# The closing scatter of a mixture-of-experts layer: how token indices are fetched and how the puts are shared out

## The edit

The token indices of a batch's ranks for one expert come by one call that loads several registers from adjacent elements of `tokrow`, placed ahead of the wait, without the runtime check of bounds. Batch 2 is now put by SP (ranks 0 to 2), ACT (3 to 5) and POOL (6 and 7). SP's own wait for landing moves from the end of an expert to ahead of the next expert's puts. ACT starts its own batch at `new_ready` 2 and waits for 3 before the shared batch.

```diff
--- before.py
+++ after.py
@@ -1479,22 +1479,27 @@
         w_in = s.sems("w_in0 w_in1")
         hid_ready, hb_ready, act_ready, o_ready, out_steps, same_ready, summed, new_ready = s.sems(
             "hid_ready hb_ready act_ready o_ready out_steps same_ready summed new_ready")
-        put_by_sp, put_by_act, put_by_pool, rest_by_act, rest_by_pool, passed = s.sems(
-            "put_by_sp put_by_act put_by_pool rest_by_act rest_by_pool passed")
+        put_by_sp, put_by_act, put_by_pool, rest_by_sp, rest_by_act, rest_by_pool = s.sems(
+            "put_by_sp put_by_act put_by_pool rest_by_sp rest_by_act rest_by_pool")
         block = s.block()
         xt = d["outflat"]
         MERGES = 4 + B * (3 + TOPK)
 
-        def put(eng, e, b, ranks, sem):
-
-            for k in ranks:
-                t = eng.value_load(tokrow[0:1, bass.ds(e * BK + (b * TOPK + k), 1)], min_val=0, max_val=TOK - 1)
+        def tokens(eng, e, b, ranks):
+
+            _, found = nc.values_load_multi_w_load_instructions(
+                tokrow[0:1, bass.ds(e * BK + (b * TOPK + ranks.start), len(ranks))], (eng.engine,), min_val=0,
+                max_val=TOK - 1, skip_runtime_bounds_check_because="an index of a token is under their count")
+            return found
+
+        def put(eng, e, b, ranks, found, sem):
+
+            for k, t in zip(ranks, found):
                 eng.dma_start(xt[:, b, bass.ds(t, 1)], new[:, b, k, bass.ds(e, 1)], allow_slow_non_contiguous=True
                               ).then_inc(sem, 16)
 
-
-
-        MINE = 5
+        SHARED = 2
+        SP_RANKS, ACT_RANKS, POOL_RANKS = range(0, 3), range(3, 6), range(6, TOPK)
 
         @block.sync
         def _(sp):
@@ -1540,10 +1545,26 @@
                 for half in range(2):
                     sp.wait_ge(o_ready, 2 * t + half - 1)
                     load2(t, half)
+            def scatter(e, first):
+
+                own = tokens(sp, e, 0, range(TOPK))
+                if not first:
+                    sp.wait_ge(put_by_sp, 16 * TOPK * e)
+                put(sp, e, 0, range(TOPK), own, put_by_sp)
+                rest = tokens(sp, e, SHARED, SP_RANKS)
+                if first:
+                    sp.wait_ge(new_ready, SHARED + 1)
+                else:
+                    sp.wait_ge(rest_by_sp, 16 * len(SP_RANKS) * e)
+                    sp.wait_ge(rest_by_act, 16 * len(ACT_RANKS) * e)
+                    sp.wait_ge(rest_by_pool, 16 * len(POOL_RANKS) * e)
+                put(sp, e, SHARED, SP_RANKS, rest, rest_by_sp)
             sp.wait_ge(new_ready, 1)
-            with sp.Fori(0, EXPERTS) as e:
-                put(sp, e, 0, range(TOPK), put_by_sp)
-                wait_alone(sp, put_by_sp, 16 * TOPK * (e + 1), passed)
+            scatter(0, True)
+            with sp.Fori(1, EXPERTS) as e:
+                scatter(e, False)
+            sp.wait_ge(put_by_sp, 16 * TOPK * EXPERTS)
+            sp.wait_ge(rest_by_sp, 16 * len(SP_RANKS) * EXPERTS)
 
         @block.tensor
         def _(pe):
@@ -1606,17 +1627,27 @@
             a(rstd[:], var[:], ACT.Exp, scale=-0.5).then_inc(rstd_ready, 1)
             act.wait_ge(hb_ready, 1)
             a(hh[:], hb[:], ACT.Gelu).then_inc(act_ready, 1)
-            act.wait_ge(new_ready, 3)
-            put(act, 0, 1, range(TOPK), put_by_act)
-            put(act, 0, 2, range(MINE), rest_by_act)
+            def scatter(e, first):
+
+                own = tokens(act, e, 1, range(TOPK))
+                if not first:
+                    act.wait_ge(put_by_act, 16 * TOPK * e)
+                put(act, e, 1, range(TOPK), own, put_by_act)
+                rest = tokens(act, e, SHARED, ACT_RANKS)
+                if first:
+                    act.wait_ge(new_ready, SHARED + 1)
+                else:
+                    act.wait_ge(rest_by_act, 16 * len(ACT_RANKS) * e)
+                    act.wait_ge(rest_by_sp, 16 * len(SP_RANKS) * e)
+                    act.wait_ge(rest_by_pool, 16 * len(POOL_RANKS) * e)
+                put(act, e, SHARED, ACT_RANKS, rest, rest_by_act)
+            act.wait_ge(rows_in, 32)
+            act.wait_ge(new_ready, 2)
+            scatter(0, True)
             with act.Fori(1, EXPERTS) as e:
-                act.wait_ge(put_by_act, 16 * TOPK * e)
-                put(act, e, 1, range(TOPK), put_by_act)
-                act.wait_ge(rest_by_act, 16 * MINE * e)
-                act.wait_ge(rest_by_pool, 16 * (TOPK - MINE) * e)
-                put(act, e, 2, range(MINE), rest_by_act)
+                scatter(e, False)
             act.wait_ge(put_by_act, 16 * TOPK * EXPERTS)
-            act.wait_ge(rest_by_act, 16 * MINE * EXPERTS)
+            act.wait_ge(rest_by_act, 16 * len(ACT_RANKS) * EXPERTS)
 
         @block.vector
         def _(dve):
@@ -1699,18 +1730,25 @@
                 for k in range(TOPK):
                     pool.indirect_dma_start(xg[:, b * TOPK + k], None, d["x3t"].rearrange("s t c -> (s t) c"),
                                             bass.IndirectOffsetOnAxis(ap=rowi[:, b, k:k + 1], axis=0)).then_inc(got, 16)
+            def scatter(e, first):
+
+                own = tokens(pool, e, 3, range(TOPK))
+                if not first:
+                    pool.wait_ge(put_by_pool, 16 * TOPK * e)
+                put(pool, e, 3, range(TOPK), own, put_by_pool)
+                rest = tokens(pool, e, SHARED, POOL_RANKS)
+                if not first:
+                    pool.wait_ge(rest_by_pool, 16 * len(POOL_RANKS) * e)
+                    pool.wait_ge(rest_by_sp, 16 * len(SP_RANKS) * e)
+                    pool.wait_ge(rest_by_act, 16 * len(ACT_RANKS) * e)
+                put(pool, e, SHARED, POOL_RANKS, rest, rest_by_pool)
             pool.wait_ge(rows_in, 32)
             pool.wait_ge(new_ready, B)
-            put(pool, 0, 3, range(TOPK), put_by_pool)
-            put(pool, 0, 2, range(MINE, TOPK), rest_by_pool)
+            scatter(0, True)
             with pool.Fori(1, EXPERTS) as e:
-                pool.wait_ge(put_by_pool, 16 * TOPK * e)
-                put(pool, e, 3, range(TOPK), put_by_pool)
-                pool.wait_ge(rest_by_pool, 16 * (TOPK - MINE) * e)
-                pool.wait_ge(rest_by_act, 16 * MINE * e)
-                put(pool, e, 2, range(MINE, TOPK), rest_by_pool)
+                scatter(e, False)
             pool.wait_ge(put_by_pool, 16 * TOPK * EXPERTS)
-            pool.wait_ge(rest_by_pool, 16 * (TOPK - MINE) * EXPERTS)
+            pool.wait_ge(rest_by_pool, 16 * len(POOL_RANKS) * EXPERTS)
 
 
 SCRATCH = {
```

## The computation

```python
def _L1_ffn_ref(x, gate_w, gate_b, weight1, weight2):
    B, S, D, E, H, O, K = (512, 2048, 128, 64, 512, 128, 8)
    Bn, Sn, Dn = x.shape                                  # here 4, 65536, 128
    logits = jnp.einsum('bsd,ed->bse', x, gate_w) + gate_b
    probs = jax.nn.softmax(logits, axis=1)
    vals, idx = jax.lax.top_k(probs.transpose(0, 2, 1), K)
    topv = vals.transpose(0, 2, 1)
    topi = idx.transpose(0, 2, 1)
    flat_idx = topi.reshape(Bn, K * E)
    gathered = jnp.take_along_axis(x, flat_idx[:, :, None], axis=1)
    ...
    weighted = jnp.einsum('beo,bke->bkeo', out, topv).reshape(Bn, K * E, O)
    outputs = jnp.zeros((Bn, Sn, O), dtype=x.dtype)
    outputs = outputs.at[jnp.arange(Bn)[:, None], flat_idx].add(weighted)
    return outputs

x = x + _L0_conv_ref(_ln_c(x), ...)          # linear attention on x of (4, 128, 256, 256)
t = _to_tokens(x)
t = t + _L0_ffn_ref(_ln_t(t), ...)           # a recurrence over tokens
x = _from_tokens(t, x)
x = x + _L1_conv_ref(_ln_c(x), ...)          # spectral gating at half resolution
t = _to_tokens(x)
t = t + _L1_ffn_ref(_ln_t(t), ...)           # experts: each picks 8 tokens of a batch
x = _from_tokens(t, x)
```

## Baseline

| | before |
|---|---|
| measured time, median of 3 | 13152.64 us (13149.92 to 13155.22) |
| span of the profiled execution | 13208.4 us |
| PE, DVE, ACT, POOL busy over the span | 72%, 71%, 49%, 45% |
| first put of SP, ACT, POOL | 12156.9, 12193.8, 12213.2 us |
| last put of SP, ACT, POOL | 12946.3, 13204.6, 13194.6 us |
| puts of SP, ACT, POOL | 512, 832, 704 |

### Its profile

The page is one execution under the profiler, slowest core; times in us unless marked ns, Lnnn a source line. Parts: engine busy times, 40 slices in busy tenths (PEclk is TensorE's granted clock), DMA queues, the critical chain, the costliest instruction groups (busy, mean ns, idle before and its releaser), DMA issues. The chain is left out here.

```text
span 13208.4 us, 139012 instructions
## 1 busy us (share of the span) xinstructions
PE 9445.3 (72%) x29618; PEld 5686.1 (43%) x29618; DVE 9316.4 (71%) x14284; ACT 6498.6 (49%) x10583; POOL 5908.4 (45%) x4758
## 2 busy tenths in 40 slices
PE   6877777778777775665665566898998999968000
PEld 3444444444444432222222225898994333327000
DVE  3988888889888878888888886345247999971000
ACT  2767667677676765555555452111115777750000
POOL 0666666566666634344334432011015767750333
PEclk8988888898898897888888788999999999985555
DMA  3455545545455443333333331101107888863110
GB/s 117 80 89 92 95 83 91 94 91 87 91 94 96 84 133 145 145 124 137 150 127 124 142 135 61 52 6 47 52 18 207 244 246 248 242 191 89 1 1 1
DMA packets 1453429, 1438.12 MB, mean 109 GB/s; under 512 B 256865, under 2 KB 1373473, under 8 KB 1423457
## 3 DMA queue, kind: packets, MB, share of 16 engines
q1 hardware_dynamic: 1309602, 1431.52, 39.9%
q10 hardware_dynamic: 119808, 0.48, 0.5%
q0 software_dynamic: 23552, 1.46, 0.2%
HBM read 692.40 MB, written 740.32 MB: 108 GB/s over the span
## 5 line engine op out<-in xcount | busy, mean ns | idle before, releaser
L767 PE MATMUL rn_pv<-rn_wy,g_VT 128*128 128x256 f32 x2160 | 1018.3, 646 | 896.0 <-ACT rn_wy L894 630.2
L944 POOL TENSOR_TENSOR rn_xr<-rn_xr,rn_xn 128x512 f32<-128x512 f32 x512 | 701.1, 1369 | 1877.2 <-DVE rn_xn L844 1877.2
L894 ACT ACTIVATE rn_wy<-rn_pv,g_bnss 128x256 f32<-128x256 f32 x1088 | 769.3, 719 | 1006.6 <-DVE rn_pv L824 1006.2
L408 POOL TENSOR_TENSOR ap_x_low<-ap_x,ap_x_high 128x512 fp32r<-128x512 f32 x512 | 657.6, 1284 | 1158.5 <-DVE ap_x_high L81 1157.3
L767 PEld LDWEIGHTS rn_pv<-rn_wy,g_VT 128*128 128x128 f32 x2160 | 513.2, 241 | 1398.7 <-ACT rn_wy L894 654.5
L81 DVE CAST ap_sq_high<-ap_sq 128x512 fp32r<-128x512 f32 x1024 | 882.3, 900 | 303.5 <-issue 295.9
L81 DVE CAST ap_x_high<-ap_x 128x512 fp32r<-128x512 f32 x1024 | 933.9, 912 | 10.5 <-DMA ap_x<-in_x 9.8
L824 DVE SCALAR_TENSOR_TENSOR rn_pv<-rn_wy,g_bnss,rn_pv 128x256 f32<-128x256 f32 x1088 | 729.1, 678 | 295.8 <-PE rn_pv L767 240.1
L1425 POOL TENSOR_TENSOR es_x<-es_rr,es_up 128x512 f32<-128x512 f32 x512 | 729.1, 1424 | 443.6 <-DVE es_up L1366 443.6
L396 POOL TENSOR_TENSOR ap_sq_low<-ap_sq,ap_sq_high 128x512 fp32r<-128x512 f32 x512 | 702.4, 1372 | 439.1 <-DVE ap_sq_high L81 438.7
L420 POOL TENSOR_TENSOR ap_x_low<-ap_x,ap_x_high 128x512 fp32r<-128x512 f32 x512 | 667.0, 1303 | 326.3 <-DVE ap_x_high L81 326.3
(11 more groups left out here) (239 smaller groups left out, 26622.1 us busy)
## 6 DMA issues: line engine op xcount, KB each, us to landing
rn_wy<-s_wxs SPq DMA_DIRECT2D x34, 4096.0 KB, 22.8
ap_x<-in_x SPq DMA_DIRECT2D x64, 2048.0 KB, 9.1
s_x1s<-ap_x SPq DMA_DIRECT2D x64, 2048.0 KB, 22.1
s_wxs<-ap_wx SPq DMA_DIRECT2D x64, 2048.0 KB, 16.7
rn_xr<-s_x1s SPq DMA_DIRECT2D x32, 4096.0 KB, 15.0
s_rs<-rn_xr SPq DMA_DIRECT2D x32, 4096.0 KB, 11.1
es_rr<-s_rs SPq DMA_DIRECT2D x64, 2048.0 KB, 19.8
out_dram<-es_x SPq DMA_DIRECT2D x64, 2048.0 KB, 14.1
```

Of the source, the lines that this page charges most:

```text
L408: nc.gpsimd.tensor_tensor(by_windows(x1_low, slot), tile_of(x1, slot), by_windows(x1_high, slot), ALU.subtract).then_inc(low1_ready, 1)
L767: mm(pv[i], g["VT"][:], rhs, start=True, stop=True).then_inc(product_ready[i], 1)
L894: a(wy[:, half, cols(i), k], pv[i], ACT.Sigmoid, bias=g["bnss"][:, 1:2]).then_inc(y_ready[i], 1)
L944: t(flat(xr, half)[:, c], flat(xr, half)[:, c], xn[:, u % 4], ALU.add).then_inc(r_ready, 1)
```

## Expected

ACT's own instruction stream was taken to bound the closing scatter; puts, loads, loop and landing gave 9.7 us an expert, ending at 12844 us against 13208 profiled, 364 us less. Predicted 12790 us, range 12680 to 12950.

## Measured

The edit saved 2.8% of the run time.

The changed kernel takes 12781.7 us (median of four runs, 12773.6 to 12787.2), the kernel before 13151.3 us beside it: a ratio of 0.972, 95% interval 0.9706 to 0.9733. That is 370 us less. The profiled execution of the changed kernel spans 12785.2 us. The profiled execution of before, at 13208.4 us, was 57 us longer than its measured time, all of it ahead of the scatter: POOL's first put stands at 12213.2 us there and at 12156.1 us here. So the traces are compared from POOL's first put to the end: 995 us before, 629 us after, 366 us less, which is the measured gain.

What follows compares the result with a forecast made beforehand.

Steps and rivals of the forecast that it cites:

- What bounds the kernel: In the closing scatter, ACT is bound by its own instruction stream: puts 1.15 us apart, only 0.35 us of it DMA issue.
- Cost of a put: In the scatter after the change, 0.55 to 0.7 us on ACT, 0.7 to 0.9 us on POOL; ten are 7 to 9.
- Cost of the multi-register load: Two loads an expert add 0.6 us if count doesn't matter, 2.8 us if each register costs 0.28 us.
- Landing: Puts land in 2.1 us typically, up to 5.1; shared puts and next load cover most, 0.5 us an expert allowed.
- The sum: An expert of the scatter costs 8 to 12 us, likeliest 9.7; from POOL's start at 12213 the end is 12844 us.
- loop, branch and waits: Per expert of the scatter, the forecast added about 0.4 us for loop and branch.
- The way to a slower kernel: Every expert exposes the longest landing, puts stay 1.15 us: 17.8 us an expert, about 13280 us; slower by over 0.2%: chance 0.03.

## Afterwards

### Why the prediction was right in its total and wrong in two of its terms

The main cause of the measured 370 us is that the load of the token index, with its check, left the put. Before, each of ACT's 832 puts cost 1.15 us, of which only 0.35 us was the DMA issue; the token load (0.28 us), its address (0.05), the bound (0.15) and the assertion (0.02), with four pauses of 0.03 us, were 0.62 us. The check's part of that (bound, assertion and their pauses) is 0.23 us by these rows and the load's 0.39 us; no run took off one without the other. With the loads batched and the old sharing of puts kept, the kernel took 12823.4 us where before took 13151.2 and the whole change 12781.5: all but the split is worth 328 us, the three-way split 42 us on top. Those 328 us also hold the smaller parts of the change (the loads ahead of the waits, ACT's earlier start, SP's later wait), which weren't run alone. The split by itself, with a checked load in each put, gave 112 us (13099.2 against 13211.3 us on another chip). The two gains, 328 and 112 us, don't add up to the 370 because the split takes two puts off ACT, and each of those is worth 1.15 us only as long as a put costs that. With the loads batched POOL is the last engine, and the split takes one put of 0.64 us off it, 41 us in 64 experts.

- **What bounds the kernel: right.** The prediction had ACT bound by its own instruction stream, with no landing on the path. The chain of waits over the old scatter has landings in 4.9% of it. The split alone, with a load in each put, confirmed it: POOL waited 17 us for its own landings in 888 us, and took 13.8 us an expert at 1.27 us a put.
- **Cost of a put: right in kind, too high.** 0.55 to 0.7 us were forecast on ACT and 0.7 to 0.9 us on POOL; 0.54 and 0.64 us were measured. The register operation of 0.15 us went along with the assertion, which the forecast had left open. Ten puts on POOL are 6.4 us, where 7 to 9 us stood in the sum. The 1.4 us from which the forecast worked for POOL was its old expert shared out over eleven puts, loop and stop with it; the put itself was 1.27 us.
- **Cost of the multi-register load: within its bounds.** The forecast had 0.6 us for two loads if the count doesn't matter and 2.8 us if it does. It doesn't: 0.55 us for eight registers on ACT, 0.57 us for eight and 0.52 us for two on POOL. But a load of several costs twice that of one (0.28 us), and one of three registers 0.7 us, so two were 1.1 to 1.3 us.
- **Landing: the step that failed.** The forecast took 2.1 us from the kernel before, held it to be mostly covered by the shared puts and the next load, and allowed 0.5 us. With puts twice as fast, landing doubled to 4.0 us, landings make up 49.6% of the new chain, and POOL waits 1.2 us an expert for its own puts. The forecast had added ten puts and a remainder of the landing; in most experts (POOL waits in 51 of 63) POOL's own batch now sets the time: eight puts (5.1 us), the stop (0.5 us) and the landing of the last of them (4.2 us, median) are the 9.8 us of an expert, and the shared puts and loads run beneath that landing. With half the elements in a put, at the same pace of experts, landing fell to 1.7 us, so the elements in flight lengthen it. With odd experts sent to a second array, so that nobody waits for the expert just before, the waits went and an expert took 9.25 us, at still longer landings.
- **A term that was missing: POOL's stop.** Once an expert POOL pauses between two puts of its own batch, 0.5 us in the mean in the changed kernel, for room among its descriptors. With a descriptor scratch of 3072 bytes in place of 2048, in the kernel with the loads alone, the pauses came every 16.5 puts and no longer every 11. They were there before too (0.36 us, ahead of the fourth put of each expert), inside the 1.4 us a put of the forecast, so the term is 0.1 us larger than what that already held; with the old sharing of puts it is 1.0 us. The Trainium skill, "DMA: Bandwidth & Descriptors", section "SWDGE vs HWDGE vs iDMA", tells that GpSimd's DMAs have their descriptors written by software into rings in SBUF, while SP's and ACT's are fed by hardware. By that, a stop for want of descriptors would be POOL's alone, and the trace agrees: in the changed kernel, from 12212 us on, none of ACT's or SP's DMA issues took over 0.39 us.
- **The sum: right because two errors cancelled.** 9.7 us an expert were forecast, 9.8 us came. POOL's ten puts were 1.6 us cheaper than the middle of their range, while exposed landings and stops were 1.2 us dearer than the 0.5 us allowed, and loop, branch and waits already met 0.7 us in place of 0.4. The closeness of the total, 12790 against 12781.7 us, is luck. (Its terms give 8.5 to 12.7 us an expert, not quite the 8 to 12 that were stated.)
- **The way to a slower kernel did not come.** It needed every expert to expose the longest landing (5.1 us) at the old 1.15 us a put. The landings did pass 5.1 us at times (up to 6.9 us), but puts got shorter by more than half, and about 3 us of the landing that POOL waits for still run beneath the shared puts and the loads.

What stays open: at the same scratch the stops come every 10 puts where POOL has ten an expert and every 11 where it has eleven, once an expert either way, which a plain count of puts in the scratch doesn't give; the scratch changes how rare they are, but it alone doesn't explain this figure. Why landings lengthen was shown only as far as the number of elements and the pace go. Nor was the changed kernel run with a larger scratch, nor with its loads behind the waits, so what the place of the loads is worth by itself wasn't measured. The changed kernel wasn't run on the chip of the kernels with half the elements and with a second array either, and those two ran once each; their times are set against it by the stretch from POOL's first put to the end.

### What to carry to other kernels

Where engines do nothing but issue small DMAs, price one issue from the sequencer's rows, not from the DMA row alone: here 0.62 of the 1.15 us of a put was fetching, bounding and asserting its index, and one load of several registers took that away at the price of two single loads. Then expect the landing to grow: a landing read at the old pace is a lower bound, so redo the sum with it doubled before you call it hidden. Judge the parts of a change against each other on one chip, since the same kernel stood at 0.9807 of the kernel before on one chip and at 0.9749 on another, some 76 us, where the smaller part was worth 42 us.

### What the runs showed of the hardware

- A load of registers from SBUF costs 0.28 us for one register and 0.52 to 0.57 us for two, five or eight; only three registers are dearer, 0.68 us on SP, 0.71 on ACT and 0.74 on POOL (medians).
- POOL's puts pause for descriptor room every 11 puts of 128 elements with 2048 bytes of scratch and every 16.5 with 3072; with 64 elements every 20, where the same kernel with 128 had every 10. A pause took at least 0.3 us, and up to 5.0 us where it ended 0.41 us after an earlier put had landed.
- A put of 64 elements costs SP and ACT more to issue than one of 128: 0.495 and 0.517 us against 0.338 and 0.365 us. POOL's cost hardly changes (0.521 against 0.537 us).
- The landing of a 0.5 KB put of 128 separate elements went from 1.5 us (two engines at the old pace) through 2.3 (three) to 4.0 us (three at the new pace) as the puts got denser, and was 1.7 us with 64 elements at the new pace.
